# First attention: picks counted by pairs of base-16 digits, eight queries to a matmul

**Profile.** One profiled execution on the slowest core, in us unless ns is written; L12 is line 12 of the kernel. 1 busy time (PEld: TensorE's weight loads), 2 busy tenths in 40 slices (PEclk: granted clock), 3 DMA queues, 4 the chain that ended last, 5 costly groups with the idle time before them and its releaser, 6 DMA issues.

```text
span 1334.6 us, 25600 instructions
## 1 busy us (share of the span) xinstructions
PE 1139.0 (85%) x7749; PEld 987.4 (74%) x7749; DVE 1020.1 (76%) x2474; ACT 856.5 (64%) x1732; POOL 589.2 (44%) x446
## 2 busy tenths in 40 slices
PE   7787878845699999989999998999999899999986
PEld 3566666723388888878888887888888788888883
DVE  7878878669568788768777876878788678777855
ACT  4344434634267777767777776777777677777762
POOL 0211111025055555545555654555556455555660
PEclk9799989966599999999999999999999999999998
DMA  3000000000111221121112212111221211112200
GB/s 103 1 1 1 1 1 0 1 32 0 41 37 38 53 54 42 31 71 36 37 38 52 57 31 71 36 36 36 51 51 38 71 36 37 37 37 52 51 1 16
DMA packets 30149, 47.26 MB, mean 35 GB/s; under 512 B 5904, under 2 KB 18960, under 8 KB 30096
## 3 DMA queue, kind: packets, MB, share of 16 engines
q1 hardware_dynamic: 30096, 46.65, 14.7%
HBM read 15.14 MB, written 0.52 MB: 12 GB/s over the span
## 4 chain that ended last, share of the span: by engine, by line
PE 40%; DVE 24%; ACT 21%; issue 11%; DMA 2%; DVEq 1%; SPq 1%; ACTq 1%; POOL 0%; POOLq 0%
ACT KA L1096 9%; PE PS L798 7%; PE PS L778 5%; DVE onehot L1197 5%; ACT PH L1124 5%; ACT PR L1125 4%; PE PS L838 4%; PE PS L822 4%; PE PS L823 4%; PE PS L840 4%; PE PS L849 3%; DVE negsplit L1560 3%; DVE T L1259 2%; PE PS L592 2%; ACT P L980 2%
## 5 line engine op out<-in xcount | busy, mean ns | idle before, releaser
L501 POOL TENSOR_TENSOR PL<-PR,PH 123x512 fp32r<-123x512 f32 (+1 forms) x416 | 532.7, 1281 | 435.3 <-ACT PR L1125 345.8
L1124 ACT ACTIVATE PH<-PS 123x512 fp32r<-123x512 f32 (+1 forms) x416 | 248.4, 597 | 159.5 <-PE PS L823 153.2
L1546 DVE TENSOR_REDUCE negpart<-PS 128x1 f32<-128x400 f32 (+1 forms) x512 | 283.7, 572 | 51.9 <-PE PS L798 34.0
L838 PE MATMUL PS<-PH,VH 123*128 123x256 f32 (+1 forms) x832 | 276.5, 343 | 13.9 <-ACT PH L1124 13.9
L1125 ACT ACTIVATE PR<-PS 123x512 f32<-123x512 f32 (+1 forms) x416 | 247.7, 596 | 0.0
L1521 DVE SCALAR_TENSOR_TENSOR KB<-PS,WP,KA 64x400 fp32r<-64x400 f32 (+1 forms) x256 | 162.1, 633 | 98.8 <-ACT KA L1096 97.0
L822 PE MATMUL PS<-QA,KA 128*123 128x256 f32 (+1 forms) x832 | 221.9, 289 | 6.7 <-DVE QB L1567 6.3
L840 PE MATMUL PS<-PH,VL 123*128 123x256 f32 (+1 forms) x832 | 226.1, 282 | 0.0
L823 PE MATMUL PS<-QB,KB 128*123 128x256 f32 (+1 forms) x832 | 215.7, 281 | 0.0
L798 PE MATMUL PS<-KA,QA 128*128 128x400 f32 (+1 forms) x512 | 193.9, 381 | 4.3 <-DVE negpart L1546 2.4
L838 PEld LDWEIGHTS PS<-PH,VH 123*128 123x128 f32 (+1 forms) x832 | 158.2, 190 | 42.5 <-ACT PH L1124 22.2
(11 more groups left out here) (151 smaller groups left out, 1579.3 us busy)
## 6 DMA issues: line engine op xcount, KB each, us to landing
KA<-KA SPq DMA_DIRECT2D x64, 200.5 KB, 2.8
KA<-KA SPq DMA_DIRECT2D x64, 200.0 KB, 3.1
WP<-in_wqkv SPq DMA_DIRECT2D x32, 193.0 KB, 2.8
QB<-QA SPq DMA_DIRECT2D x32, 128.0 KB, 3.1
CT<-in_ctxT SPq DMA_DIRECT2D x4, 801.0 KB, 4.4
WO<-in_wout SPq DMA_DIRECT2D x32, 64.5 KB, 1.8
X<-in_x SPq DMA_DIRECT2D x1, 512.0 KB, 4.5
AT<-in_ctx SPq DMA_DIRECT2D x1, 512.0 KB, 5.1
```

The costliest lines, as they stand in the source:

```text
L501: pool.tensor_tensor(PL[0:m, c, :], PR[0:m, c, :], PH[0:m, c, :].bitcast(F32), ALU.subtract).then_inc(s_pl, 1)
L838: pe.matmul(o, VH[0:m, u, kt, h, :], p, start=(kt == 0 and h == 0), stop=False, skip_group_check=True)
L1124: a.activation(PH[0:m, c, :], PS[0:m, 2 + c, :], ACT.Exp, scale=SCALE1).then_inc(s_ph, 1)
L1546: v.tensor_reduce(negpart[:, n % NC, n // NC:n // NC + 1], PS[:, n % 2, 0:cols], AX.X, ALU.max, negate=True)\
```

**Old kernel.**

| what | before |
|---|---|
| time, median of 3 runs | 1337.91 us (1335.98 to 1339.26) |
| the profiled execution: its span | 1334.6 us |
| TensorE matmul / VectorE / ScalarE / GpSimd busy, share of the span | 85% / 76% / 64% / 44% |
| chain that ended last: VectorE one-hots (L1197) | 5% |
| first and last mask (L1239) start | 46.7 us, 247.2 us |

**Reference program.**

```python
x = x + tanh(g_xattn[0]) * L0_xattn(layernorm(x), ctx, indices, ...)   # indices: 4 x 256 x 64, each in 0..255
x = x + tanh(g_ffn[0])   * L0_ffn(layernorm(x), ...)
x = x + tanh(g_xattn[1]) * L1_xattn(layernorm(x), ctx, ctx, ...)
x = x + tanh(g_ffn[1])   * L1_ffn(layernorm(x), ...)

def L0_xattn(x_q, x_kv, indices, ...):              # 16 heads of 8, 64 picked keys for each query
    q = (x_q @ W_q.T).reshape(b, nq, H, HD)
    c_sel = (x_kv @ W_kv_down.T)[arange(b)[:, None, None], indices]
    k, v = (c_sel @ W_kv_up.T) split in two
    attn = softmax(einsum('bqhd,bqkhd->bqkh', q, k) * SCALE, axis=2)
    return einsum('bqkh,bqkhd->bqhd', attn, v).reshape(b, nq, d) @ W_out.T
```

**Change tried.** The indices are also loaded transposed (64 picks on the partitions, twice, for the two halves of a tile) and split into a high and a low digit of base 16. One-hots of the digits of all 1,024 queries are made once, ahead of the attention, by 32 instructions of 128x512. For each tile there are four rounds in steps 0 to 3: four matmuls of 128x128 on 64 rows (eight queries each, 16 high digits by 8 queries against 16 low digits by 8 queries) and then one VectorE product with a 0/1 pattern that keeps the blocks in which both queries are the same. In step 4 sixteen matmuls of 16 columns with the same pattern turn the kept blocks into the 256 counts of 128 queries; step 5 reads them and step 6 makes the mask. The minimum of the negated scores replaces the maximum and its negation (nb). The loops over tiles are written out.

```diff
+            def count_pairs(t, r):
+                pe.wait_ge(s_dig, 1)
+                pe.wait_ge(s_pat, 1)
+                if r:
+                    pe.wait_ge(s_own, ROUNDS * t + r)
+                elif t:
                     pe.wait_ge(s_nv, t)
-                for k in PARTS[part]:
-                    last = pe.matmul(PS[:, 6, 0:KEYS0], identb[:, :], onehot[:, k, :],
-                                     start=(k == 0), stop=(k == PICK - 1))
+                rows = slice(HALF * (r // 2), HALF * (r // 2) + HALF)
+                for j in range(PER_ROUND):
+                    n = t * HALF // SIDE + r % 2 * PER_ROUND + j
+                    last = pe.matmul(PS[:, 6, j * P:(j + 1) * P],
+                                     highs[rows, n, :, :].rearrange("p d g -> p (d g)"),
+                                     lows[rows, n, :, :].rearrange("p d g -> p (d g)"),
+                                     start=True, stop=True)
+                last.then_inc(s_pairs, 1)
+
+            def count(t):
+                pe.wait_ge(s_own, ROUNDS * t + ROUNDS)
+                for low_digit in range(DIGIT):
+                    c = low_digit * DIGITS
+                    last = pe.matmul(PS[:, 6, c:c + DIGITS], own8[:, low_digit, :, :].rearrange("p i g -> p (i g)"),
+                                     pat[:, P:], start=True, stop=True)
                 last.then_inc(s_cnt, 1)
...
                     if hp < 7: scores0(t, batch, u, hp + 1)
...
-                    if after is not None and hp < NP:
-                        count_part(t + 1, hp)
+                    if after is not None and hp < ROUNDS:
+                        count_pairs(t + 1, hp)
+                    if after is not None and hp == ROUNDS:
+                        count(t + 1)
                     if hp:
                         turn0(t, hp)
                         out0(t, batch, hp - 1)
...
+            def own_pairs(t, r):
+                v.wait_ge(s_pairs, ROUNDS * t + r + 1)
+                v.tensor_tensor(own8[:, :, PER_ROUND * r:PER_ROUND * (r + 1), :]
+                                .rearrange("p b j g -> p j b g"),
+                                PS[:, 6, :].rearrange("p (j b g) -> p j b g", j=PER_ROUND, g=SIDE),
+                                pat[:, 0:P].rearrange("p (o b g) -> p o b g", o=1, g=SIDE)
+                                .to_broadcast([P, PER_ROUND, DIGIT, SIDE]), ALU.mult).then_inc(s_own, 1)
...
+                if what == "k":
+                    for d in range(2 * (n - 2), 2 * (n - 2) + 2):
+                        v.tensor_scalar(highs[:, :, d, :], dhigh[:, :].rearrange("p (n g) -> p n g", g=SIDE),
+                                        float(DIGIT * d), None, ALU.is_equal)
+                        ins = v.tensor_scalar(lows[:, :, d, :],
+                                              dlow[:, :].rearrange("p (n g) -> p n g", g=SIDE),
+                                              float(d), None, ALU.is_equal)
...
             def max0(t, u, hp, more, between=None):
...
-                if more and hp < NP:
-                    picks(t + 1, hp)
-                if more and hp == NP:
+                if more and hp < ROUNDS:
+                    own_pairs(t + 1, hp)
+                if more and hp == ROUNDS + 1:
                     read_counts(t + 1)
-                if more and hp == NP + 1:
+                if more and hp == ROUNDS + 2:
                     make_mask(t + 1, 1 - u)
                 if between is not None:
                     between()
                 for r in range(2):
                     last = v.tensor_tensor_reduce(T0[:, hp % 2, r, :],
                                                   PS[:, hp % 2, r * KEYS0:(r + 1) * KEYS0],
-                                                  mask[:, u, :], SCALE0, -3e38, ALU.add, ALU.max,
+                                                  mask[:, u, :], -SCALE0, 3e38, ALU.add, ALU.min,
                                                   mx0[:, 2 * hp + r:2 * hp + r + 1])
                 last.then_inc(s_t0, 1)
-                v.wait_ge(s_t0, n + 1)
-                v.tensor_scalar(nb0[:, 2 * hp:2 * hp + 2], mx0[:, 2 * hp:2 * hp + 2], -1.0, None,
-                                ALU.mult).then_inc(s_nb, 1)
```

More of the change, by code:

```diff
@@ L28 @@
 KT0 = KEYS0 // P
-PARTS = [range(0, 11), range(11, 22), range(22, 33), range(33, 44), range(44, 54), range(54, 64)]
-NP = len(PARTS)
+DIGIT = 16
+DIGITS = KEYS0 // DIGIT
+SIDE = P // DIGIT
+HALF = P // 2
+ROUNDS, PER_ROUND = 4, 4
 SCALE0 = HD0 ** -0.5
@@ L73, with program @@
 PI_DOWN = 3.1415925
-def program(nc, x, ctxT, ctx0, idx, gates, wq4, wk4, select, wdT, wvT, woT, w1, b1, theta, wre, wim,
+def program(nc, x, ctxT, ctx0, idx, idxT, pattern, gates, wq4, wk4, select, wdT, wvT, woT, w1, b1, theta, wre, wim,
             w2, b2, wqkv, wout, bo, gamma, beta, wgT, wupT, wdnT, out):
@@ L129, in program @@
         idxf = eb("idxf", [P, NT, PICK])
+        digi = eb("digi", [P, ROWS // 2], I32)
+        lowi = eb("lowi", [P, ROWS // 2], I32)
+        dhigh = eb("dhigh", [P, ROWS // 2], BF16)
+        dlow = eb("dlow", [P, ROWS // 2], BF16)
+        patf = eb("patf", [P, P + DIGITS])
+        pat = eb("pat", [P, P + DIGITS], BF16)
+        own8 = eb("own8", [P, DIGIT, ROUNDS * PER_ROUND, SIDE], BF16)
         onehot = eb("onehot", [P, PICK, KEYS0], BF16)
@@ L138, in program @@
         mx0 = eb("mx0", [P, H0])
-        nb0 = eb("nb0", [P, H0])
         sum0 = eb("sum0", [P, 2, H0])
@@ L166, in program @@
         C0, CKV = AT[:, 0, :], AT[:, 1, :]
+        highs, lows = (onehot[:, PICK // 2 * n:PICK // 2 * n + PICK // 2, :]
+                       .rearrange("p k n -> p (k n)").rearrange("p (n d g) -> p n d g", d=DIGIT, g=SIDE)
+                       for n in range(2))
         early.close()
@@ L210, in program @@
             "prologue_matmuls", "prologue_stored", "prologue_parts"))
-        s_idxf = sem("idx_float")
-        s_oh, s_cnt, s_c1, s_log, s_nv, s_mask = (sem(n) for n in (
-            "onehot_ready", "counts_ready", "count1_ready", "log_ready", "never_ready", "mask_ready"))
+        s_pat, s_dig, s_low = sem("pattern_ready"), sem("digits_ready"), sem("low_digit_ready")
+        s_pairs, s_own = sem("digit_pairs_counted"), sem("own_pairs_kept")
+        s_cnt, s_c1, s_log, s_nv, s_mask = (sem(n) for n in (
+            "counts_ready", "count1_ready", "log_ready", "never_ready", "mask_ready"))
         s_qm = sem("masked_q_ready")
-        s_s0, s_t0, s_nb, s_p0, s_pt, s_pts, s_o0, s_rec, s_on0, s_ot, s_ots, s_y0 = (
-            sem(n) for n in ("l0_scores", "l0_max", "l0_negmax", "l0_probs", "l0_probsT",
+        s_s0, s_t0, s_p0, s_pt, s_pts, s_o0, s_rec, s_on0, s_ot, s_ots, s_y0 = (
+            sem(n) for n in ("l0_scores", "l0_max", "l0_probs", "l0_probsT",
                              "l0_probsT_stored", "l0_out", "l0_recip", "l0_normed", "l0_outT",
@@ L350, in _ @@
             sp.dma_start(w0[:, 0, :], wdT).then_inc(s_c0, 16)
-            sp.dma_start(idxi[:, :, :], idx.rearrange("(t p) k -> p t k", p=P)).then_inc(s_idx, 16)
+            sp.dma_start(digi[:, :], idxT).then_inc(s_idx, 16)
+            sp.dma_start(patf[:, :], pattern).then_inc(s_idx, 16)
             sp.dma_start(wk[:, :, :], wk4).then_inc(s_w0, 16)
@@ L371, in reload @@
                 sp.dma_start(X[:, :, :], x.rearrange("(t p) d -> p t d", p=P)).then_inc(g_xl, 16)
+                sp.dma_start(idxi[:, :, :], idx.rearrange("(t p) k -> p t k", p=P)).then_inc(g_xl, 16)
             def load_block(b, t, j, n):
@@ L462, in _ @@
                     .then_inc(s_const, 1)
+            pool.wait_ge(s_idx, 16 * 2)
+            pool.tensor_copy(pat[:, :], patf[:, :]).then_inc(s_pat, 1)
             pool.wait_ge(s_const, 2)
@@ L515, in _ @@
         def _(pe):
-            def count_part(t, part):
-                pe.wait_ge(s_oh, NP * t + part + 1)
-                if part == 0 and not (isinstance(t, int) and t == 0):
-                    pe.wait_ge(s_nv, t)
-                for k in PARTS[part]:
-                    last = pe.matmul(PS[:, 6, 0:KEYS0], identb[:, :], onehot[:, k, :],
-                                     start=(k == 0), stop=(k == PICK - 1))
+            def count_pairs(t, r):
[4 more added lines that the diff above has]
+                elif t:
+                    pe.wait_ge(s_nv, t)
+                rows = slice(HALF * (r // 2), HALF * (r // 2) + HALF)
[12 more added lines that the diff above has]
+                                     pat[:, P:], start=True, stop=True)
                 last.then_inc(s_cnt, 1)
@@ L553, in _ @@
                 if n in (12, 13, 15, 17):
-                    count_part(0, (12, 13, 15, 17).index(n))
+                    count_pairs(0, (12, 13, 15, 17).index(n))
             pe.wait_ge(s_proe, len(JOBS))
@@ L630, in attend0 @@
                         project0(t - 1)
-            for part in range(4, NP):
-                count_part(0, part)
+            count(0)
             pe.wait_ge(s_range, 1)
@@ L636, in _ @@
```

(65 more changed lines are left out.)

**Outcome.** New time over old: 1.028, so slower.

The changed kernel takes 1375.48 us (median of 4 runs, 1368.25 to 1377.75) where the kernel before takes 1337.81 us in the same session: a ratio of 1.028, 95% interval 1.025 to 1.032, slower by 37.7 us. The profiled execution of after is its fastest, 1368.25 us with a span of 1366.4 us, 31.8 us over the span of before.

The account below looks back on a forecast made before the run. Bound by a ring of waits between engines in steps 0 to 3: four steps of 4.9 us (19.6) plus the others make 31.3 us a tile; seven tiles at 2.7 more add 19 us, giving 1357 us, range 1336 to 1390.

Parts of the forecast that it names:

- the ring: Steps 0 to 3: kept blocks precede the maximum, wait for pair matmuls behind the next scores; transposes wait for that maximum's exponentials.
- The sum behind 1357: Counting tile at 31.3 us against 28.6, seven tiles adding 19 us, prologue about equal: kernel forecast 1357 us.
- the 19 us that the forecast added: First attention: seven counting tiles at 2.7 us more each, 31.3 us a tile where one took 28.6.
- prologue: Ahead of the first attention's tiles: stays about equal, with 32 wider comparisons for 64.
- forecast of slower: Whole kernel: chance 0.78 for slower, 0.13 for faster, 0.09 for within 0.3%.
- expected saving: Six counting steps of a tile: 2.2 us of one-hots a step and the 0.2 us negation leave VectorE.
- ring step: Steps 0 to 3: nothing of the ring overlaps, so 4.9 us each where a step took about 3.5.
- TensorE's part up to the pair matmuls: In steps 0 to 3, from the transposes' start to the end of the scores: 1.87 us.
- other four steps: Steps 4 to 7 of a counting tile: 3.3 us, twice 2.9, then 2.3; odd normalisation perhaps 0.3 more.
- a fall of the granted clock: TensorE idle over half of each step 0 to 3; a fall there adds most of a microsecond per step, widening range upwards.
- The mask: In each counting tile: should run before GpSimd starts on the next queries, taking 0.43 us instead of 2.6.

**Why the prediction was right or wrong.**

**The direction and the ring were right, the number in part by luck.** The forecast was 1357 us (1336 to 1390); measured were 1375.5 us against 1337.8 before. The main cause of the slowdown is a ring of waits through three engines: the product that VectorE makes from the pair counts stands ahead of the row minima of its step and waits for matmuls that TensorE issues behind the next step's scores, and TensorE's next transposes wait for those minima through ScalarE. With the product moved behind the minima, and every instruction kept, the kernel took 1273.6 us, 102 us less, and a counting tile 20.3 us instead of 34.0.

The sum behind 1357 was made at full clock. At a nearly full clock (0.96, kept up by filler matmuls whose result nothing uses) the changed kernel took 1339.3 us, level with before. So the 19 us that the forecast added should have been about 1.5, and nearly all of the 37.7 us measured came through TensorE's clock, which the ring pulled down and the sum left out. Errors of opposite sign kept 1357 near: seven tiles priced about 10 us too high (31.3 us each against 29.9) and a prologue 5 us too high stood in for part of the 36 us of the clock. The forecast of slower held because the clock fell.

**Where the expected saving went.** The new counting does make the attention cheaper: with the product moved behind the minima it is 64 us faster than before, 1273.6 against 1337.9. The ring takes 66 us at a nearly full clock (1339.3 us with filler matmuls that keep the clock up), and TensorE's lower clock in the ring another 36 us.

**The price of a ring step: nearly right.** The forecast put it at 4.9 us at full clock, from the rows. At full clock it is 5.1 to 5.4 us (from product to product, in the kernel with the fillers). In the shortest, product, minima and exponentials took 0.61, 0.80 and 1.14 us start to start, as forecast; TensorE's part up to the pair matmuls took 2.04 us and not 1.87, with the projection of the tile before in it, and from the pair matmuls to the product it was 0.53 us and not 0.4. Of the longer ones, one holds the normalisation between product and minima, and in the other the value matmuls wait for ScalarE's copy too.

**The other four steps: too dear.** I gave a tile 31.3 us at full clock; with the fillers it takes 29.9 in the mean, and 30.1 where the clock is full throughout (from 134.11 to 164.24 us). Three intervals from product to product make 15.8 us of the latter, so 14.3 us are left for the rest of the tile, where my terms made 31.3 - 3 x 4.9 = 16.6 us. The steps without pairs overlap better than my sum of them allowed.

**The step that failed: the clock stood outside the sum.** The forecast named a fall of the granted clock as a reason for a wide range upwards, said that it would add most of a microsecond to a ring step, and put nothing for it into 1357. It fell: the mean granted clock in the counting tiles was 0.79 against 0.94 before, and the profile shows both levels, 2.4 and 1.2 GHz, in turn within a tile. Eight value matmuls that take 1.16 us at the high level take 1.9 to 2.1 us at the low one, and they lie in the ring: two intervals from product to product took 6.86 and 6.63 us, and with the fillers, at full clock, the same two took 5.37 and 5.12, so the fallen clock costs 1.5 us in such a step. With the fillers, at a clock of 0.96, a tile was 4.0 us shorter, which is 28 us of the span. A row of before that could have told it is in its timeline; after 3.2 us without a matmul the four transposes took 1.04 us, where others took 0.66:

```profile
160.53 1.04 PE L579 MATMUL PS<-ident,P 128*128 128x128 f32 x4 [3.20 <-ACT P L980]
```

**The clock follows from the ring, not from the missing one-hot matmuls.** The kernel with the product moved has the same 984 matmuls in its counting tiles and a clock of 0.98. The Trainium skill, TensorE: Matmul & The Clock Gate, section "What's actually happening", says that the throttled state is the default and that activity releases it; the runs agree, at 0.79 with the ring, 0.96 with the same ring and filler matmuls, and 0.98 with the ring opened.

**The mask: right.** It was to run before GpSimd starts on the next queries and take 0.43 us in place of a median of 2.56; it takes 0.43 us, a good 2 us less in a tile. In the trace of before a mask that began at 155.43 us, under a GpSimd product of 154.57 to 158.17, ended at 158.45, while the last one, with GpSimd idle, took 0.43. The Trainium skill, SBUF — State Buffer, section "SBUF: two separate sides", states that a VectorE instruction with two SBUF inputs and a GpSimd instruction that reads SBUF shut each other out: whichever starts first holds the port that they share for its whole length. The trace of before agrees, and so does that row minima, with one input in PSUM, kept their 0.42 us under GpSimd in the trace of after.

**The prologue: missed, in the kernel's favour.** I called it even; the first mask came 5.2 us sooner. The digit one-hots took 0.20 us start to start for 512 columns, as much as the old ones for 256, and the last old one-hots, 4.28 us for four of them where the others took 0.87, had run beside a GpSimd product.

The sum of the terms as measured: 7 tiles x 5.3 us - 5.2 us = 32 us of span in the profiled execution, its fastest; the median is 7 us more, at a lower clock.

**What to carry to other kernels.**

Before moving work from a busy engine into a hand-over between engines, follow one item around all queues and ask whether any wait is for something issued later in another engine's order than what depends on it; such a ring adds every duration in it, however little work is left. Work for the next tile belongs behind the instruction that this tile's chain waits for, not ahead of it: here moving two lines was worth 102 us. And where a change makes TensorE wait in every step for two other engines, as here, work the sum out with the matmuls at the lower clock level too, and weigh it in the forecast itself and not only in the range.

**What the runs showed of the hardware.**

Adding 336 matmuls whose result nobody reads made the kernel 36 us faster, because TensorE's mean granted clock in the counting tiles rose from 0.79 to 0.96. In the changed kernel the clock was at half speed in part of every tile; the longest gaps between matmuls seen in the tile from 145 to 179 us were 2.7 to 3.2 us. With the pair matmuls ahead of the scores those gaps, between 111 and 134 us, were shorter, 2.0 to 2.7 us, and the clock was no higher, 0.72. So the longest gap alone does not tell which of these kernels is granted more. In the kernel with the product moved the gaps seen between 125 and 139 us were at most 1.2 us, and the clock was 0.98.
